# LN1 of the next batch moved into the projections, router probabilities in one operation, softmax inverse after the head's low half

### What does this kernel compute?

```python
mod = (_silu(c) @ wmod).reshape(8, 6, 1, -1)
sa, ca, ga, sb, cb, gb = (mod[:, i] for i in range(6))      # ga, gb kept at least 0.25 in size
h = _layernorm(x) * (1 + ca) + sa                           # LN1
q, k, v = heads(h @ Wq.T), heads(h @ Wk.T), heads(h @ Wv.T); q, k = _rope(q), _rope(k)
attn = softmax(causal(q @ k.T / sqrt(128)))                 # 16 heads of 512 x 512
x = x + ga * ((attn @ v) @ Wo.T)
h = _layernorm(x) * (1 + cb) + sb                           # LN2
probs = softmax(h @ gate_w.T); weights, indices = top_k(probs, 2)
y = sum over 15 experts of swiglu_i(h) * combine[:, i];  z = swiglu_shared(h)
x = x + gb * (y + z)
```

### What was edited?

Three edits. The statistics of LN1 of batch b+1 (`statistics`, `inverse_std`) go from head 2 or 3 of attention b to chunk 4 of projection phase b, and its eight DVE operations (`modulate_first`, `modulate_first_rest`) from heads 4 to 8 to chunks 7 to 11; the numbering of the statistics and one wait follow the new order. The router's four scalings by the inverse of the sum become one operation with a broadcast. In a head, DVE makes the low half of the head before the inverse of the row sums of head h+3, and not after it.

```diff
+        def ln1_s(b):
+            return b if b < 2 else 2 * b - 2
+        def ln2_s(b):
+            return min(2 * b + 3, B + b)
...
 POOL, project_phase
                     rope_sum(b, n)
+                    if n == 4 and b + 1 < B:
+                        inverse_std(ln1_s(b + 1))
...
 POOL, attention
                     if b + 1 < B:
-                        if h == 3:
-                            inverse_std(ln1_n(b + 1))
...
             def modulate_first(b, i):
-                dve.wait_ge(mean_var, ln1_n(b) + 1)
+                dve.wait_ge(mean_var, ln1_s(b) + 1)
                 dve.wait_ge(rows_a_loaded, b * 16 + 16)
-                if b > 1:
-                    dve.wait_ge(ln2_scaled, (b - 1) * TT)
+                if b > 2:
+                    dve.wait_ge(ln2_scaled, (b - 2) * TT)
...
 DVE, project_phase
                     rot_products(b, n)
+                    if b + 1 < B:
+                        if n == 4:
+                            if b == 0:
+                                dve.wait_ge(x_loaded, 16)
+                            statistics(ln1_s(b + 1), (b + 1) * TT)
+                        if 8 <= n < 8 + TT:
+                            modulate_first_rest(b + 1, n - 8)
+                        if 7 <= n < 7 + TT:
+                            modulate_first(b + 1, n - 7)
...
 DVE, attention
                         transposed_p(b, h + 1, (2,))
+                    head_lo(b, h)
                     if h + AHEAD < NH:
                         inverse(b, h + AHEAD)
-                    head_lo(b, h)
...
                     if after:
-                        if h == 2:
-                            if b == 0:
-                                dve.wait_ge(x_loaded, 16)
-                            statistics(ln1_n(b + 1), (b + 1) * TT)
-                        if 5 <= h < 5 + TT:
-                            modulate_first_rest(b + 1, h - 5)
-                        if 4 <= h < 4 + TT:
-                            modulate_first(b + 1, h - 4)
...
 DVE, router_choice
-                for i in range(TT):
-                    last = nc.vector.tensor_scalar(prob[:, i, 0:E], ex[:, i, 0:E], lsum[:, 2, i:i + 1], None, ALU.mult)
-                last.then_inc(route_step, 1)
+                nc.vector.tensor_tensor(prob[:, :, 0:E], ex[:, :, 0:E], lsum[:, 2, :].unsqueeze(2).to_broadcast([128, TT, E]),
+                                        ALU.mult).then_inc(route_step, 1)
```

More of the change, by code:

```diff
@@ L568, in attention @@
                         if h == 0:
-                            inverse_std(ln2_n(b - 1))
+                            inverse_std(ln2_s(b - 1))
                         if h == 2 and b > 1:
@@ L799, in modulate_first_rest @@
                 dve.wait_ge(ln1_scaled, b * TT + i + 1)
-                dve.wait_ge(rstd_set, ln1_n(b) + 1)
+                dve.wait_ge(rstd_set, ln1_s(b) + 1)
                 nc.vector.scalar_tensor_tensor(hm_a[:, i, :], xn[:, i, :], rstd[:, i:i + 1], rows_a[:, 0, :],
@@ L804, in normalise @@
             def normalise(b, i):
-                dve.wait_ge(mean_var, ln2_n(b) + 1)
-                dve.wait_ge(rstd_set, ln2_n(b) + 1)
+                dve.wait_ge(mean_var, ln2_s(b) + 1)
+                dve.wait_ge(rstd_set, ln2_s(b) + 1)
                 nc.vector.tensor_scalar(xn[:, i, :], xs[:, b * TT + i, :], mv[:, i, 0:1], rstd[:, i:i + 1],
@@ L811, in modulate_last @@
             def modulate_last(b):
-                n = ln2_n(b)
+                n = ln2_s(b)
                 dve.wait_ge(mean_var, n + 1)
@@ L979, in attention @@
                             dve.wait_ge(x_updated, 2 * b)
-                            statistics(ln2_n(b - 1), (b - 1) * TT)
+                            statistics(ln2_s(b - 1), (b - 1) * TT)
                         if h in (1, 2):
```

### What does the profiler show before the change?

How to read it: one execution, slowest core, us unless ns; L and a number is a source line. 1 busy time by engine, 2 the same in 40 slices (tenths; PEclk the granted TensorE clock), 3 DMA queues, 4 the chain that set the end, 5 groups by cost and what they waited for, 6 DMA issues and landing times.

```text
span 1567.3 us, 29633 instructions
## 1 busy us (share of the span) xinstructions
PE 1330.4 (85%) x9791; PEld 910.6 (58%) x9791; DVE 1309.1 (84%) x3120; ACT 787.5 (50%) x2179; POOL 859.2 (55%) x1058
## 2 busy tenths in 40 slices
PE   3589998899989898988998899889998619999960
PEld 1246665565656565655665666556565508888850
DVE  6689878988988888989889887898788478999968
ACT  3167536644762576266526753764476324444430
POOL 0365457466646665566557565746665141155555
PEclk7899999999999999999999999999999859999985
DMA  6620230033004101410240023003230163344437
GB/s 225 183 52 7 48 89 5 27 89 74 25 15 112 45 24 31 106 35 25 60 101 11 31 75 88 17 9 102 61 123 27 59 187 99 79 127 124 129 100 267
DMA packets 78640, 121.32 MB, mean 77 GB/s; under 512 B 11695, under 2 KB 49714, under 8 KB 77372
## 3 DMA queue, kind: packets, MB, share of 16 engines
q1 hardware_dynamic: 66588, 96.18, 22.8%
q0 software_dynamic: 7680, 19.06, 3.6%
q10 hardware_dynamic: 4224, 4.19, 0.8%
HBM read 49.96 MB, written 29.57 MB: 51 GB/s over the span
## 4 chain that ended last, share of the span: by engine, by line
PE 38%; DVE 24%; ACT 16%; issue 11%; POOL 7%; DMA 2%; POOLq 1%; SPq 1%; DVEq 0%
PE ps L1228 11%; ACT pr L663 11%; PE ps L1230 11%; PE ps L1229 11%; POOL results L615 5%; DVE negm L902 4%; PE ps L1324 4%; DVE qk_lo L889 2%; ACT qk_hi L675 2%; ACT pt_hi L670 1%; DVE bst L780 1%; DVE v_lo L894 1%; DVE qk_lo L918 1%; DVE hm_a L801 1%; DVE xn L808 1%
## 5 line engine op out<-in xcount | busy, mean ns | idle before, releaser
L529 POOL TENSOR_TENSOR pr<-pr,rinv 128x512 f32<-128x512 f32 (+3 forms) x512 | 366.2, 745 | 280.8 <-DVE rinv L907 280.8
L663 ACT ACTIVATE pr<-ps,negm 128x512 f32<-128x512 f32 (+3 forms) x512 | 267.5, 536 | 151.6 <-DVE negm L902 150.4
L519 POOL TENSOR_TENSOR rt<-rt 128x512 f32<-128x512 f32 x160 | 216.6, 1361 | 185.7 <-DMA rt<-turn 184.9
L670 ACT ACTIVATE pt_hi<-ps 128x512 f16<-128x512 f32 (+1 forms) x384 | 175.5, 529 | 127.7 <-PE ps L1324 126.7
L1228 PE MATMUL ps<-qk_hi 128*128 128x512 f16 (+3 forms) x512 | 158.7, 310 | 75.7 <-ACT pr L663 69.4
L902 DVE TENSOR_REDUCE negm<-ps 128x1 f32<-128x512 f32 (+3 forms) x512 | 221.8, 477 | 0.0
L913 DVE SCALAR_TENSOR_TENSOR pt_lo<-ps,pt_hi 128x512 f16<-128x512 f32 (+1 forms) x384 | 213.8, 588 | 3.5 <-ACT pt_hi L670 3.5
L649 ACT CAST qk_hi<-rt 128x512 f16<-128x512 f32 x160 | 98.5, 622 | 222.7 <-POOL rt L519 222.7
L1324 PE MATMUL ps<-ident,pr 128*128 128x128 f32 x1280 | 168.2, 280 | 15.7 <-DVE pt_lo L913 13.7
L889 DVE TENSOR_TENSOR qk_lo<-rt,qk_hi 128x512 f16<-128x512 f32 x160 | 148.5, 928 | 29.1 <-ACT qk_hi L649 29.1
L1324 PEld LDWEIGHTS ps<-ident,pr 128*128 128x128 f32 x1280 | 144.7, 145 | 24.4 <-issue 15.3
(11 more groups left out here) (196 smaller groups left out, 3189.0 us busy)
## 6 DMA issues: line engine op xcount, KB each, us to landing
rt<-turn SPq DMA_DIRECT2D x320, 128.0 KB, 2.3
xt<-expert_in SPq DMA_DIRECT2D x80, 130.0 KB, 2.1
yk<-results SPq DMA_DIRECT2D x16, 512.0 KB, 6.8
stage<-w_t SPq DMA_DIRECT2D x4, 1408.0 KB
expert_in<-hm_b SPq DMA_DIRECT2D x8, 512.0 KB, 5.2
xt<-expert_in SPq DMA_DIRECT2D x32, 128.0 KB, 2.2
out<-yo ACTq DMA_DIRECT2D x8, 512.0 KB, 5.2
xs<-x SPq DMA_DIRECT2D x1, 3584.0 KB, 13.1
```

Of the source, the lines that this page charges most:

```text
L519: nc.gpsimd.tensor_tensor(rt1[:, r, :], rt1[:, r, :], rt2[:, r, :], ALU.subtract).then_inc(qk_rotated, 1)
L529: last = nc.gpsimd.tensor_tensor(p, p, rinv[:, slot, i:i + 1].to_broadcast([128, w]), ALU.mult)
L663: nc.scalar.activation(pr[:, slot, P_AT[i]:P_AT[i] + w], ps[:, bank, col:col + w], ACT.Exp, bias=negm[:, slot, i:i + 1], accum_out=rsum[:, ...
L670: nc.scalar.activation(pt_hi[:, h % 2, at:at + w], ps[:, bank, 0:w], ACT.Copy, scale=PSCALE).then_inc(probs_t_hi, 1)
```

### How fast was the old version?

| | |
|---|---|
| time, median of 3 (lowest to highest) | 1568.07 us (1568.01 to 1568.53) |
| the profiled execution: time, span | 1568.9 us, 1567.3 us |
| mean granted TensorE clock | 0.944 |
| busy PE, DVE, POOL, ACT | 1330.4, 1309.1, 859.2, 787.5 us |
| chain that ended last, by engine | PE 38%, DVE 24%, ACT 16%, issue 11%, POOL 7% |

### Faster or slower?

The edit saved 1.7% of the run time.

The changed kernel takes 1541.09 us (median of 4, 1539.57 to 1543.03) against 1568.04 us: a ratio of 0.9829, 95% interval 0.9814 to 0.9845. That is 27 us or 1.7% faster, inside the range forecast (1515 to 1549), but 10 us short of the 37 us forecast. With a margin of 2%, inside which a time counts as the same, this outcome is "the same", to which the forecast gave a chance of 0.05; by the interval alone the kernel is faster.

The account below looks back on a forecast made before the run. A DVE and ACT loop, not PE, was taken to bound each batch's first ten heads; six middle batches give 36 us, the last 3, the first loses 2: 37 off 1568, so 1531 us, range 1515 to 1549.

Parts of the forecast that it names:

- What bounds the heads: First ten heads of a batch's attention: a loop between DVE and ACT, not PE, holds them; up to about 12 us winnable.
- Attention, middle batches: Attention of six middle batches: some 11 us of shortening each, counted as 7 us because PE becomes limit and other work stays.
- the one on the new order: Attention heads: low half, 0.58 us on the chain, fits DVE's idle time before the inverse; about 4 us a batch.
- The move's own term: Attention, middle batch: LN1's eight operations leave the chain, 4.1 us, and its statistics, estimated at 1.7 us.
- The single scaling: Router in attention: three of four scalings of 0.51 us vanish, 1.5 us a batch.
- Projections, middle batches: Projection phases: LN1 takes 5.8 us of DVE's room, mostly fits; 1 us charged a batch.
- the strongest way to the other side: Projections: DVE becomes the limit, 5.8 us return in every batch and queue the heads; 1574 us, chance of slower 0.05.
- The first batch: First batch: its projections have no output product for PE, so it loses about 2 us.
- The last batch and what follows it: Last batch, which has no LN1 to move: some 3 us won.
- 3.5 of its 12 us: Attention, 540 to 610 us: PE's clock averages 0.95, which accounts for a further 3.5 us beside its idle time.

### Why the forecast held, and where its sum was too large

The main cause of the gain is the move of LN1 out of the attention phase. With the move alone the kernel took 1554.55 us, 13.9 us below the kernel before; with the two other edits and no move 1554.29 us, 14.1 us below; the three together take 27 us off, so on top of the other two the move is worth 13.2 us. The move is about half of the gain, and the rest is the new order in the head (7.3 us alone) and the single router scaling (6.8 us more).

- **What bounds the heads.** The forecast had the first ten heads of a middle batch held by a loop of DVE and ACT with PE waiting, up to 12 us to be won in a batch. That much was right: from head 0 to head 9 of batch 3, PE's idle time fell from 7.2 us of 57.0 to 3.5 us of 50.2, and in the chain of waits DVE's low half and LN1 gave way to PE's products and transposes in the heads between the first and the router's. The 12 us were read in a batch that also lost time to the clock (below); a middle batch's attention won 5.7 us.
- **Attention, middle batches: 42 us counted, 34 measured** (84.2 us to 78.5, six times). The step that was mis-sized is the one on the new order: the low half, 0.58 us on the chain in a head, was taken to fit into DVE's idle time before the inverse of the row sums, "about 4 us over the heads that matter". With the new order alone a middle batch's attention loses 0.6 us (3.6 in six; the first and the last batch's attention win 1.0 and 1.9 us, the experts behind them 0.7, and the whole edit took 7.3 us off by the medians). Two things stood against it. Half of the inverse's wait, 29.4 of 58.3 us over the whole execution, seems only to have changed its place: with the new order alone DVE's wait for ACT's high half of the same head grew by that much. And in heads that carry LN1, DVE is busy 41.75 of 44 us with the new order, so idle time was not what held them. A wait of 0.5 us at one instruction of a loop isn't 0.5 us off the loop.
- **The move's own term** was forecast at 5.8 us a middle batch in attention and measures 4.4 alone (84.2 to 79.8); between batches that lost no time to the clock it is 3.9, alone (83.7 to 79.8) and on top of the two other edits (82.4 to 78.5). With the move alone the head that carried the statistics fell from 7.1 to 5.3 us; two heads that carried LN1's scalings fell from 5.4 and 5.5 to 5.0 and 5.1 and stop there, since that is about what PE needs for a head. In the first batch of the changed kernel, heads 1 to 9, which carry no other work, take 5.0 us each with PE busy throughout (the row's columns are length, busy PE, PEld, DVE, ACT, POOL, clock, DMA):

```profile
...
120.00:163.00 43.00, 42.97 (x329) 28.52 (x327) 33.95 (x77) 34.27 (x108) 23.57 (x35) 1.00 0.00 1
...
```

The single scaling was put at 1.5 us a batch and measures 1.0 (83.6 to 82.6). The forecast added its terms up to some 11 us and cut them to 7 for PE's limit and the work that stays; measured one by one they are 4.4, 0.6 and 1.0, and 5.7 together, so the terms themselves were too large.
- **Projections, middle batches: 1 us a batch counted, 1.0 measured** (61.1 to 62.1). The two agree only as means. Batches 1 and 2 still take 61.1 and 61.3 us, with mostly PE's work on the chain of waits; batches 3 to 5 take 62.7 to 63.0 us, with DVE's work on it for 45 to 52 us; batch 6 takes 61.8. So the strongest way to the other side, that DVE becomes the projections' limit and LN1's 5.8 us come back in every batch, came true in part: in three batches, at under 2 us each. Why in these batches is not shown; with the move alone batches 4 and 5 pay (63.2 and 63.0 us) and batch 3 does not (61.1). Elsewhere DVE's room, 4.6 to 11.2 us in 50 us before and 3.7 and 4.1 us now, took LN1's work. A piece of the chain in such a phase of the changed kernel (start us, us, engine and line; `rt`, `turn` and `qk_lo` are rope, `xn` is LN1):

```profile
...
637.60 1.41 DVE xn L800
639.01 0.61 DVE qk_lo L895
639.95 0.38 issue
640.32 0.68 DVE turn L890
...
```

- **The first batch: a loss of 2 us counted, 4.9 measured** (projections +7.6, attention -2.7). It was seen that PE has no output product to do there. But DVE's work grew by more than the 5.8 us of LN1: LN1's operations took 7.1 us there and the low halves of the rope chunks grew by 1.9, so that DVE is busy 8.3 us more, and PE waits 24.1 us for the rope products in place of 17.9. With this one LN1 put back into attention and the rest of the change kept, the kernel takes 1536.55 us, 4.5 us less than the whole change, so this part of the change costs about 5 us and the change without it is better.
- **The last batch and what follows it: 3 us counted, 3.3 measured** (attention -1.2, after the last head -2.1). This agreement is in part luck: 1.7 of the 2.1 us also appear with the move of LN1 alone, which changes nothing behind the last head, and the two other edits without the move win 2.9 us in the last batch's attention, not 1.2.

The sum: 34.2 and 3.3 us won, 6.0 and 4.9 us lost, 26.6 us in place of 37. No step had the wrong sign.

A small part of the gain is the clock's. The forecast counted 3.5 of its 12 us for it, from a stretch of batch 3. Before, stretches in the attention of batches 1 to 5 and of the last batch were granted 1.2 GHz, half of the full clock; in batch 6 there was none, and in the changed kernel there is none in batches 1 to 6. Two windows of 10 us that hold such a stretch, the first in batch 3, the second in the router's heads of batch 4:

```profile
...
560.00:570.00 10.00, 9.27 (x61) 6.53 (x62) 7.70 (x18) 7.13 (x22) 8.54 (x14) 0.83 0.06 17
...
740.00:750.00 10.00, 9.50 (x67) 6.75 (x68) 9.29 (x37) 6.39 (x21) 2.96 (x5) 0.67 0.11 26
...
```

In batch 3, and again in batch 5, the head around the first such place took 6.9 us where the same head took 5.6 in the batches without it, and the attention took 85.2 us. Batches 1, 2 and 4, with such stretches in the router's heads alone, took 83.7 to 83.8 us, like batch 6 with none. So the clock cost about 1.4 us in two batches, some 2.9 of the 34 us won in attention. In the changed kernel every head of that place takes 5.6 us. This is read from the traces; no run changed the clock by itself.

### What carries over to other kernels?

Move work out of a phase whose chain it sits on into one where its engine has room, but read that room phase by phase: the first batch, which lacked PE's output products, had none, and paid about 5 us, beside the 13 to 14 that the whole move won net; of the middle batches three paid 1.6 to 1.8 us, because DVE, and not PE, then set their pace. An idle gap ahead of one instruction is worth what the next wait behind it leaves; before counting it, ask which event the instruction moved into the gap waits for itself. Small operations on a chain are worth joining: three fewer in the router of each of the eight batches gave 6.8 us.

### What did the runs show of the hardware?

The same DVE operation took very different times according to whether POOL worked beside it. LN1's last operation, 128x256 with both tensors in SBUF, ran 466 to 906 ns before (min/median/max), with a median of 504:

```profile
...
L801 DVE SCALAR_TENSOR_TENSOR hm_a<-xn,rstd,rows_a x32: 466/504/906, 30.8 to 1043.0; 128x256 f32<-128x256 f32 x32
...
```

and 466 to 1535 ns with a median of 713 in the changed kernel, where most of them lie among POOL's rope sums:

```profile
...
L807 DVE SCALAR_TENSOR_TENSOR hm_a<-xn,rstd,rows_a x32: 466/713/1535, 31.3 to 935.5; 128x256 f32<-128x256 f32 x32
...
```

In the changed kernel the 11 that overlap no POOL instruction have a median of 474 ns, the 21 that do for over 30% of their time 866 ns; before, 477 and 904 ns. DVE's rope product, with one input in PSUM, stays at 680 to 693 ns wherever it stands, though 104 of the 160 lie beside POOL for over 30% of their time:

```profile
...
L887 DVE TENSOR_TENSOR rt<-ps,ropes x160: 680/692/693, 40.1 to 1097.8; 128x512 f32<-128x512 f32 x160
...
```

The Trainium skill (SBUF — State Buffer, Who interferes with whom) says that a DVE instruction with two SBUF inputs contends with a GpSimd instruction that reads SBUF, and one with at most one such input, outside DVE's 2-port performance modes, doesn't. The trace agrees for these two operations, with 474 and 866 ns for the one and 680 to 693 ns for the other; the router's scalings at the end of this section do not follow it so plainly. So work moved next to POOL's can grow: in the first batch's projections LN1's four last operations took 3.4 us (852 ns each):

```profile
...
L807 DVE SCALAR_TENSOR_TENSOR hm_a<-xn,rstd,rows_a 128x256 f32<-128x256 f32 x4 | 3.4, 852 | 0.0
...
L800 DVE SCALAR_TENSOR_TENSOR xn<-xs,mv,rows_a 128x256 f32<-128x256 f32 x4 | 1.9, 476 | 0.0
...
```

The router's small scalings, 128x15 with one SBUF tensor, took 220 to 870 ns, and the one operation on 128x60 that took their place, with two, 220 to 222 ns:

```profile
...
L1018 DVE TENSOR_SCALAR prob<-ex,lsum x32: 220/316/870, 290.0 to 1261.1; 128x15 f32<-128x15 f32 x32
...
```

```profile
...
L1024 DVE TENSOR_TENSOR prob<-ex,lsum x8: 220/220/222, 292.0 to 1236.8; 128x60 f32<-128x60 f32 x8
...
```

The small ones took 227 to 233 ns in the last batch's router, where POOL did nothing beside them, and up to 870 ns where POOL worked; the joined one stayed at 220 to 222 ns although POOL's scalings of the probabilities ran beside seven of the eight. Why the small ones were stretched and the joined one was not is not shown. Joining the four removed at least three times the shortest, 0.66 us, in every batch, and with it the stretching.
